# Down stage: the addition of the scaled product goes to VectorE, the clip of the rounded rows to GpSimd

### Which function is being tuned?

```python
def _act_fake_quant(x, clip_factor):
    scale = jax.nn.sigmoid(clip_factor) * jnp.max(jnp.abs(x)) / QMAX
    return jnp.clip(_ste_round(x / scale), -QMAX - 1.0, QMAX) * scale
...
h = _act_fake_quant(jax.nn.silu(gate) * up, clip_down[0])
return jnp.einsum('bsi,hi->bsh', h, _weight_fake_quant(w_down))
...
x = x + _L0_ffn_ref(_layernorm(x, axis=-1), ...)
x = x + _L1_xattn_ref(_layernorm(x, axis=-1), ctx_1024, ctx_1024, ...)   # begins with Q = query @ W_q.T + b_q
```

### Which lines change?

VectorE adds the scaled product to `x` itself, right after the scaling. GpSimd clips batches 2 to 7, under a semaphore of its own, before it takes the power for the batch two earlier; the clips of batches 0 and 1 stay on VectorE. VectorE's turn of the loop is also put in another order: scale, add, statistics, low part of `xT`, low part of the queries, normalise.

```diff
             def integers(b):
-                act.wait_ge(s["clipped"], b + 1)
+                act.wait_ge(s["clipped" if b < 2 else "clipped_pool"], b + 1 if b < 2 else b - 1)
...
+            def add(b):
+                dve.wait_ge(s["scaled_done"], 2 * (b + 1))
+                nc.vector.tensor_tensor(xs(b), xs(b), scaled[:, :, :], ALU.add).then_inc(s["x_new"], 1)
+
...
             for i in range(B + 2):
                 if i < B:
                     scale_down(i)
+                    add(i)
+                    statistics(i)
+                if 1 <= i <= B:
+                    x_low(i - 1)
                 if i >= 2:
                     q_low(i - 2)
-                if 1 <= i <= B:
-                    x_low(i - 1)
-                if i < B:
-                    statistics(i)
-                if i + 2 < B:
-                    clip(i + 2)
                 if i < B:
                     normalise(i)
...
             for i in range(B):
-                pool.wait_ge(s["scaled_done"], 2 * i + 2)
-                nc.gpsimd.tensor_tensor(xs(i), xs(i), scaled[:, :, :], ALU.add).then_inc(s["x_new"], 1)
+                if i + 2 < B:
+                    pool.wait_ge(s["rounded"], i + 3)
+                    nc.gpsimd.tensor_scalar(hs(i + 2), hs(i + 2), ROUND + QMAX, ROUND - QMAX - 1.0, ALU.min,
+                                            ALU.max).then_inc(s["clipped_pool"], 1)
                 pool.wait_ge(s["ln_done"], i + 1)
```

More of the change, by code:

```diff
@@ L1031, in ffn_down @@
     on_act, on_dve, on_pe = quant_scale(m, sb, "h_scale", ones[:, :], xn[:, 0, 0:P])
-    names = ("scale_ready", "diag_done", "row_full", "row_done", "rounded", "clipped", "h_ready", "down_full",
+    names = ("scale_ready", "diag_done", "row_full", "row_done", "rounded", "clipped", "clipped_pool", "h_ready", "down_full",
              "scaled_done", "x_new", "ln_done", "rs_done", "xn_done", "xt_full", "xt_hi", "xt_lo", "q_full", "q_hi", "q_lo",
```

### Where does the old version spend its time?

One profiled execution on the slowest core, in us unless ns is written; L12 is line 12 of the kernel. 1 busy time (PEld: TensorE's weight loads), 2 busy tenths in 40 slices (PEclk: granted clock), 3 DMA queues, 4 the chain that ended last, 5 costly groups with the idle time before them and its releaser, 6 DMA issues. The chain is left out here.

```text
span 1224.8 us, 19414 instructions
## 1 busy us (share of the span) xinstructions
PE 1016.3 (83%) x5508; PEld 670.6 (55%) x5508; DVE 863.0 (70%) x1701; ACT 682.1 (56%) x1150; POOL 264.3 (22%) x291
## 2 busy tenths in 40 slices
PE   1799999993674775479999999999999999999780
PEld 0687778873232453134556566566565665655570
DVE  5578888887797685477776766867768677674326
ACT  4355555553787772036665666656656656566422
POOL 3114444444321442651000000100101001000013
PEclk9999999997897898569999999999999999999985
DMA  6633333330010134323231222222221313110016
GB/s 208 195 109 109 108 108 108 108 91 10 26 34 9 33 105 137 88 82 86 74 92 52 75 79 63 66 74 66 72 68 53 88 51 90 49 41 19 1 31 230
DMA packets 79694, 97.63 MB, mean 80 GB/s; under 512 B 39329, under 2 KB 60705, under 8 KB 75553
## 3 DMA queue, kind: packets, MB, share of 16 engines
q1 hardware_dynamic: 74208, 91.25, 24.9%
q10 hardware_dynamic: 5440, 5.83, 1.4%
HBM read 66.40 MB, written 30.15 MB: 79 GB/s over the span
## 5 line engine op out<-in xcount | busy, mean ns | idle before, releaser
L1576 DVE TENSOR_REDUCE heads_minus_max<-banks 128x1 f32<-128x512 f32 x512 | 342.2, 687 | 179.1 <-PE banks L1714 176.6
L1498 ACT ACTIVATE heads_prob<-banks 128x512 f32<-128x512 f32 x512 | 293.1, 595 | 193.9 <-PE banks L1702 183.6
L1714 PE MATMUL banks<-heads_k_stack,heads_q_stack 96*128 96x512 f32 x512 | 216.4, 428 | 30.4 <-DMA heads_k_stack<-k_scratch 26.1
L1702 PE MATMUL banks<-heads_q_stack,heads_k_stack 98*128 98x512 f32 x512 | 220.9, 433 | 8.2 <-DMA heads_q_stack<-heads_shift_lo 7.0
L1702 PEld LDWEIGHTS banks<-heads_q_stack,heads_k_stack 98*128 98x128 f32 x512 | 96.7, 189 | 120.5 <-ACT heads_prob L1498 93.0
L1727 PE MATMUL banks<-heads_prob,heads_values 128*32 128x512 f32 x1024 | 136.8, 606 | 1.2 <-ACT heads_prob L1498 0.4
L1714 PEld LDWEIGHTS banks<-heads_k_stack,heads_q_stack 96*128 96x128 f32 x512 | 100.3, 196 | 62.2 <-DMA heads_k_stack<-k_scratch 27.1
L1673 POOL TENSOR_TENSOR heads_var_eps<-heads_mv,heads_eps_c 128x4 f32<-128x4 f32 x8 | 1.6, 199 | 539.4 <-DVE heads_mv L1639 539.4
L1686 PE MATMUL banks<-heads_x_parts,weights 128*128 128x512 f32 x288 | 85.7, 409 | 2.6 <-DVE heads_x_parts L1595 2.6
L1686 PE MATMUL banks<-c_parts,weights 128*128 128x512 f32 x288 | 83.7, 403 | 0.0
L1686 PEld LDWEIGHTS banks<-heads_x_parts,weights 128*128 128x128 f32 x288 | 53.0, 192 | 25.0 <-ACT heads_gate_g L1532 5.9
(11 more groups left out here) (247 smaller groups left out, 1731.5 us busy)
## 6 DMA issues: line engine op xcount, KB each, us to landing
heads_q_stack<-q_scratch SPq DMA_DIRECT2D x64, 256.0 KB
heads_k_stack<-k_scratch SPq DMA_DIRECT2D x64, 256.0 KB
mask_in<-in_mask SPq DMA_DIRECT2D x8, 1024.0 KB, 5.6
k_scratch<-attend_k SPq DMA_DIRECT2D x64, 128.0 KB
v_scratch<-attend_v SPq DMA_DIRECT2D x32, 168.0 KB, 6.0
heads_values<-v_scratch SPq DMA_DIRECT2D x32, 168.0 KB, 12.6
ctx_in<-in_ctxT SPq DMA_DIRECT2D x8, 512.0 KB, 6.3
x<-in_x SPq DMA_DIRECT2D x8, 512.0 KB, 6.6
```

The lines of the kernel that those rows point to most:

```text
L1498: nc.scalar.activation(prob[:, kc % 2, head, :], s2[st % 2], ACT.Exp, scale=0.25).then_inc(s["exp_done"], 1)
L1576: nc.vector.tensor_reduce(minus_max[:, ahead // 16 % 2, tile, head:head + 1], s1[st % 2], AX_X, ALU.max, negate=True).then_inc(s["max_done ...
L1702: nc.tensor.matmul(s2[st % 2], k_st[g][0:ROWS, head, kc * P:(kc + 1) * P], q_st[g][0:ROWS, head, :], start=True, stop=True).then_inc(s["s2 ...
L1714: nc.tensor.matmul(s1[st % 2], q_st[g][0:FULL, head, tile * P:(tile + 1) * P], k_st[g][0:FULL, head, :], start=True, stop=True).then_inc(s ...
```

### How fast was the old version?

| | before |
|---|---|
| median of 3 runs | 1228.0 us (1227.21 to 1230.53) |
| profiled execution, its own time | 1226.75 us |
| its span in the profile | 1224.8 us |
| busy over the span: PE, DVE, ACT, POOL | 83%, 70%, 56%, 22% |
| `ffn_down`: VectorE's first and last scaling of a product | 397.5 and 466.9 us |
| the addition on GpSimd (128 x 1024) | 8 of 2352 ns |
| the clip on VectorE (128 x 3072) | 8 of 1736 ns |
| the first step of the -1/2 power on GpSimd (128 x 4) | 1264 ns in this stage, 199 ns in `heads` |

### What was predicted before the run?

VectorE was taken to set the stage's pace. Gains of 9.6 us in six turns and about 1.2 us in turn 0, against a 2.5 us tail, net 8 us: 1220 us, 8 times in 10 between 1215 and 1226.

### What happened to the run time?

New time over old: 1.0036, so close to no change.

The kernel became slower: 1232.7 us, median of 8 executions (1231.76 to 1234.9), against 1228.01 us for the kernel before (8 executions, 1227.02 to 1230.53). The ratio is 1.0036, 95% interval 1.0026 to 1.0045.

What follows compares the result with a forecast made beforehand.

Steps and rivals of the forecast that it cites:

- A turn becomes 8.1 us: VectorE's turn in the stage: 8.52 us less the clip's 1.73 plus 1.3 for the addition, just above ScalarE's 7.8 us.
- The 10.8 us forecast for the turns: Gain in the stage's turns: 1.6 us in each of six with a clip, 9.6 us, plus about 1.2 us in turn 0.
- starts early enough to delay neither ScalarE nor the power: GpSimd's moved clip: should take 3.1 us, yet hold up neither ScalarE nor GpSimd's own power step.
- The way to a slower kernel: GpSimd's clip and VectorE collide at memory, losing most of 3.1 us in six turns, plus tail: about 1239 us; slower 0.07.
- I put this tail at 2.5 us.: End of the stage: cost of the new order, with late low part of the queries, project product and last transpose, 2.5 us.
- The stages behind shift as they are.: Stages after this one: start earlier by the net 8 us, otherwise unchanged, giving 1220 us.

### Why was the prediction wrong?

The forecast was 1220 us, 8 us faster, and the change made the kernel 4.7 us slower. The main cause is that GpSimd's clip and VectorE's normalisation exclude each other. With the change the clip falls on the normalisations of the first five batches, whose four instructions then take 2.9 to 3.9 us instead of 1.38, and the turns last 9.6 to 10.6 us. With nothing changed but the moment at which GpSimd clips, so that it is over before the normalisation, the kernel took 1223.09 us against 1227.13 us before: from 0.36% slower to 0.30% faster, about 8 us. The tail, the part of the stage behind the last normalisation, does the rest: in the trace it is 7.8 us longer to the last low part of the queries and 6.9 us longer to the next stage, and with the turns' gain eaten it alone makes the kernel slower. Semaphores are thus not the only place where these engines meet: no semaphore stands between the clip and the normalisation that it holds.

Point by point:

- "A turn becomes 8.1 us", from VectorE's own work less the clip plus the addition. Its terms were right: with the clip out of the normalisation's way a turn took 8.09 us, the addition 1.22 us (forecast 1.2), the power hid behind the low parts, and ScalarE and TensorE followed. The 10.8 us forecast for the turns stood at 11.1 us (88.31 - 77.23 us to the last normalisation) in the trace of the kernel with the clip moved.
- The step that failed is in that same sum: it put the cost to VectorE of a clip at work on GpSimd at nothing. The forecast asked only whether the clip "starts early enough to delay neither ScalarE nor the power", and that came true: in the trace of the change ScalarE never waits for GpSimd's clip, and the power's first step takes 0.20 us. It did not ask what runs on VectorE in the 2.75 us in which the clip is at work (forecast 3.1). GpSimd's order put the clip behind the power of the turn before, and in the five turns VectorE began to normalise between 0.06 us ahead of the clip's start and 0.94 us behind it. That cost 1.5 to 2.5 us a turn, where the sum had nothing.
- The way to a slower kernel was named, VectorE and GpSimd holding each other up at memory, with the very row that shows it: the 128x4 step on GpSimd took 1.62 us beside VectorE's clip and 0.2 us elsewhere. Slower was given a chance of 0.07, and this way was priced at most of 3.1 us in each of six turns; it was 1.5 to 2.5 us in five. That row showed one pair of instructions holding each other up. It did not say that the normalisation would be such a pair with the clip, but whether the two would meet can be read from the forecast's durations: by the forecast's own terms the normalisation starts 2.7 us after the statistics, the power is done 1.3 us after them, and a clip of 3.1 us that follows the power runs 1.7 us into the normalisation.
- "I put this tail at 2.5 us." This term was too small, and TensorE's clock was not in it. TensorE, idle for 3.8 and 3.1 us ahead of the last two products, ran them at 1.2 GHz, in 5.44 and 5.46 us; before they took 4.33 and 3.07. With TensorE kept busy by transposes that nobody reads, they took 3.06 and 3.05 us. To the last low part of the queries the tail then was 11.85 us, against 16.63 with the change and 8.79 before: 3.1 us for the order and 4.8 for the clock. To the next stage it was 20.67, 23.10 and 16.21 us: 4.5 for the order and 2.4 for the clock, since the query stores were issued later behind the last low part. In the median the transposes brought some 2 us, part of it in an earlier turn.
- "The stages behind shift as they are." Held: from the first load of the next stage to the end it took 735.3 us before and 736.0 after.

With the three put right (the clip moved, the transposes, one turn's order back) the kernel took 1219.74 us, 7.4 us less than before on that chip.

The Trainium skill states the exclusion on the page SBUF — State Buffer, in Who interferes with whom: VectorE and GpSimd share a pair of ports, which a VectorE instruction in a two-port mode (`tensor_scalar` can be in one) contends for, and one with two inputs from SBUF when GpSimd's instruction reads SBUF, as the clip does; the second to come waits until the first is through. The runs agree in the main: the first instruction of the normalisation (a `tensor_scalar`) ended only after the clip, the addition with both inputs in SBUF went from 1.22 to 2.68 us beside it, and the scalings, the statistics and the low parts, which read at most one full tile from SBUF, kept their times. Which mode the normalisation runs in, no run here shows. By the recorded starts the order differs in two turns: the normalisation starts 0.05 and 0.06 us ahead of the clip, and is still the one that waits.

The Trainium skill's page TensorE: Matmul & The Clock Gate, What's actually happening, says that the clock follows how busy the engine has been, with the two levels of 1.2 and 2.4 GHz. The windows agree: 0.51 and 0.50 over the last two products of the change, 1.00 over the same products behind the added transposes.

### What carries over to other kernels?

When work is moved to GpSimd, lay its duration on VectorE's timeline and read which instructions it will fall on: beside those that read one operand from PSUM, or the statistics, it cost nothing here, beside the normalisation or an addition out of SBUF it cost VectorE what it was to save. One wait that moves the start of GpSimd's instruction by a few microseconds decides between 0.30% faster and 0.36% slower. And a new order that makes TensorE wait at the end of a stage can cost twice: once for the wait, and once for the clock at which TensorE starts again.

### What did the runs show of the hardware?

- An instruction that by the profile VectorE starts 0.05 us before GpSimd's clip can still be held until the clip ends: in the first turn the first of the four normalising instructions ran 2.94 us, to 409.37, and the clip to 409.23.

```profile
406.43 2.94 DVE L1167 TENSOR_SCALAR ffn_down_xn<-x,ffn_down_mv,ffn_down_rs 128x256 f32<-128x256 f32 x1 [1.42 <-POOL ffn_down_rs L1212]
406.48 2.75 POOL L1206 TENSOR_SCALAR h<-h 128x3072 f32<-128x3072 f32 x1
```

- The hold-up appears in the trace as a long duration, with no wait in front and nobody named as its releaser. In the groups of lines it is seen only as a mean: 726 ns for the normalisation against 409 ns before.
- The exclusion works both ways: a `tensor_scalar` clip on VectorE held GpSimd's 128x4 step (1.62 us instead of 0.20), and on GpSimd the clip held VectorE's `tensor_scalar`.
- With the clip moved, the products of the turns, behind gaps of 0 to 1.9 us, took 3.04 to 3.08 us; the last two, behind gaps of 4.2 and 3.0 us, took 5.46 and 4.41 us, at a granted clock of 0.50 and 0.66 in the windows over them. The gap alone does not tell: with the change, three products behind gaps of 2.4 us took 4.35, 3.05 and 5.46 us, at 0.60, 1.00 and 0.50 in windows over them or over most of them.
